# Expert results scattered with addition into two rows a token instead of plainly into three

### What does this kernel compute?

```python
xn = _layernorm(x)                                   # (16, 512, 128)
# experts
topw, sel = jax.lax.top_k(xn @ Wg, 3)                # 3 of 12 experts a token
cw = sum over the 3 of softmax(topw) * one_hot(sel)
h = gelu(einsum('bsd,edh->ebsh', xn, Wup) + bup)     # 512 hidden
y = einsum('ebsh,ehd->ebsd', h, Wdown) + bdown
ffn = einsum('bse,ebsd->bsd', cw, y)                 # weighted sum of 3 expert results
return x + attention(xn) + ffn
```

### What was edited?

The expert results of a token go into two rows of `y_rows`, and the scatter adds to what the row holds. Tiles with an even number add to one row, those with an odd number to the other. The rows are zeroed by one 512 KB transfer a batch, issued by SyncE in attention. A scatter waits until that of the tile two before has landed. At the end each batch loads two rows a token and makes two additions, in a ring of six buffers.

```diff
-Y_RING = 5
+Y_RING = 6
-    put("result", K * (p + P * np.arange(NT)[None, :]))
+    put("result", 2 * (p + P * np.arange(NT)[None, :]))
-    y_rows = nc.dram_tensor("y_rows", (T * K + PT * P * PR, D), F32, kind="Internal").ap()
+    y_rows = nc.dram_tensor("y_rows", (2 * (T + PT * P * PR), D), F32, kind="Internal").ap()
-    y_t = y_rows[0:T * K, :].rearrange("(b c p k) d -> b p c (k d)", c=CH, p=P, k=K)
+    y_t = y_rows[0:2 * T, :].rearrange("(b c p u) d -> b p c (u d)", c=CH, p=P, u=2)
+    y_zero_t = y_rows[0:2 * T, :].rearrange("(b p q) d -> b p (q d)", p=P, q=2 * CH)
...
             def stage_b(b):
                 last = known(b, B - 1)
+                if known(b, 0):
+                    sp.wait_ge(zero_rows_set, 1)
+                sp.dma_start(at(y_zero_t, b), zero_rows[:]).then_inc(y_zeroed, 16)
...
+            pool.wait_ge(y_zeroed, 16 * B)
+
             def stage_c(n):
                 for j in range(LAST if known(n, ROUNDS_C) else RING):
+
+                    if j >= 2:
+                        wait(pool, y_stored[j - 2], stored(n, j - 2) + 16 * blocks(n, j - 2))
+                    else:
+                        wait(pool, y_stored[j + RING - 2], stored(n, j + RING - 2))
                     wait(pool, y_ready, RING * n + j + 1)
...
                         pool.indirect_dma_start(y_rows, bass.IndirectOffsetOnAxis(result_at[j][:, c:c + 1], 0),
-                                                ring_y[j][:, c, :], None).then_inc(y_stored[j], 16)
+                                                ring_y[j][:, c, :], None, compute_op=ALU.add).then_inc(y_stored[j], 16)
...
-                dve.tensor_copy(result_at[j][:, 0:nb], ring_x[j][:, 0:nb, D].bitcast(U32))
+                dve.tensor_scalar(result_at[j][:, 0:nb], ring_x[j][:, 0:nb, D].bitcast(U32), float(j % 2), None, ALU.add)
...
-                for k in range(K):
-                    if k > 0:
-                        dve.wait_ge(combine_step, (K - 1) * b + k)
-                    dve.tensor_tensor(acc, acc, y_got[b % Y_RING][:, :, k, :], ALU.add
-                                      ).then_inc(combine_step if k < K - 1 else combined, 1)
+                for u in range(2):
+                    if u > 0:
+                        dve.wait_ge(combine_step, b + 1)
+                    dve.tensor_tensor(acc, acc, y_got[b % Y_RING][:, :, u, :], ALU.add
+                                      ).then_inc(combined if u > 0 else combine_step, 1)
```

More of the change, by code:

```diff
@@ L109, in constant_table @@
     put("minus_half", -0.5)
-    put("result", K * (p + P * np.arange(NT)[None, :]))
+    put("result", 2 * (p + P * np.arange(NT)[None, :]))
     put("pad", p + P * np.arange(PT)[None, :])
-    put("pad_row", T * K + (p + P * (np.arange(PT * PR)[None, :] // PR)) * PR + np.arange(PT * PR)[None, :] % PR)
+    put("pad_row", 2 * (T + (p + P * (np.arange(PT * PR)[None, :] // PR)) * PR + np.arange(PT * PR)[None, :] % PR))
     put("expert", np.arange(E)[None, :])
@@ L222, in build @@
         place = sb("place", [P, NT])
+        zero_rows = sb("zero_rows", [P, 2 * S])
         result_at = [sb(f"result_at{j}", [P, MT // P], U32) for j in range(RING)]
@@ L256, in build @@
         res_c, norm_c = (fin[:, u * S:(u + 1) * S].rearrange("p (c d) -> p c d", d=D) for u in range(2))
-        y_got = [big[:, j * S * K:(j + 1) * S * K].rearrange("p (c k d) -> p c k d", k=K, d=D) for j in range(Y_RING)]
+        y_got = [big[:, j * S * 2:(j + 1) * S * 2].rearrange("p (c u d) -> p c u d", u=2, d=D) for j in range(Y_RING)]
         first_consts_loaded = sem("first_consts_loaded")
@@ L276, in build @@
         step = sem("step")
+        zero_rows_set, y_zeroed = sems("zero_rows_set y_zeroed")
         picks_ready, ranks_done, ranks_read, gaps_ready, exp_ready, scattered = sems(
@@ L451, in load_y @@
                     sp.wait_ge(combined, b - Y_RING + 1)
-                sp.dma_start(y_got[b % Y_RING][:].rearrange("p c k d -> p c (k d)"), y_t[b]).then_inc(y_back[b % Y_RING], 16)
+                sp.dma_start(y_got[b % Y_RING][:].rearrange("p c u d -> p c (u d)"), y_t[b]).then_inc(y_back[b % Y_RING], 16)
             def store_out(b):
@@ L486, in _ @@
                 if b == 3:
+                    pool.memset(zero_rows[:], 0.0).then_inc(zero_rows_set, 1)
                     for c in range(SLOTS_B):
@@ L534, in _ @@
                 pool.wait_ge(scattered, 16 * (PT + NT * k))
-                pool.tensor_scalar(big_rows[:, :, D].bitcast(I32), const("result"), float(k), None, ALU.add
-                                   ).then_inc(result_rows_set, 1)
+                if k == 0:
+                    pool.tensor_scalar(big_rows[:, :, D].bitcast(I32), const("result"), 0.0, None, ALU.add
+                                       ).then_inc(result_rows_set, 1)
                 if k > 0:
                     pool.tensor_copy(big_rows[:, :, D + 1], choice_w[:, :, k]).then_inc(result_rows_set, 1)
-                pool.wait_ge(result_rows_set, 3 + 2 * k)
+                pool.wait_ge(result_rows_set, 3 + k)
                 for t in range(NT):
```

### Where does the old version spend its time?

The page is one execution under the profiler, slowest core; times in us unless marked ns, Lnnn a source line. Parts: engine busy times, 40 slices in busy tenths (PEclk is TensorE's granted clock), DMA queues, the critical chain, the costliest instruction groups (busy, mean ns, idle before and its releaser), DMA issues.

```text
span 803.8 us, 30611 instructions
## 1 busy us (share of the span) xinstructions
PE 721.6 (90%) x10929; PEld 661.5 (82%) x10929; DVE 476.1 (59%) x1498; ACT 369.9 (46%) x991; POOL 478.2 (59%) x586
## 2 busy tenths in 40 slices
PE   2995999999999999998999999999999999999400
PEld 2774988898898888897999999999999999999400
DVE  5979566666666666684444444555555545553386
ACT  4793445445454545453444444444444444444200
POOL 4333877777767777723866666666666666665400
PEclk9997999999999999999999999999999999999855
DMA  6531333333333333327787777788888777777599
GB/s 202 183 119 41 117 88 96 93 79 98 90 88 96 79 95 96 93 63 251 236 263 259 256 254 255 255 254 256 257 257 254 257 254 255 256 258 234 166 379 355
DMA packets 138483, 151.39 MB, mean 188 GB/s; under 512 B 50576, under 2 KB 115232, under 8 KB 138448
## 3 DMA queue, kind: packets, MB, share of 16 engines
q1 hardware_dynamic: 125520, 123.78, 50.5%
q0 software_dynamic: 12928, 27.17, 9.5%
HBM read 111.15 MB, written 39.73 MB: 188 GB/s over the span
## 4 chain that ended last, share of the span: by engine, by line
PE 64%; DMA 13%; SPq 11%; DVE 5%; issue 5%; ACT 2%; POOL 1%; POOLq 0%; ACTq 0%
PE bank L744 22%; PE e_banks L733 12%; PE bank L733 10%; SPq L336 7%; DMA kept_v<-v_sb 7%; DMA big<-y_rows 4%; PE e_banks L614 3%; PE bank L599 3%; PE e_banks L722 3%; PE bank L691 2%; PE bank L686 2%; SPq L326 2%; PE bank L698 2%; PE bank L604 1%; ACT big L777 1%
## 5 line engine op out<-in xcount | busy, mean ns | idle before, releaser
L554 POOL DMA_INDIRECT y_rows<-route_buf,result_at x203 | 198.7, 979 | 58.8 <-issue 56.8
L541 POOL DMA_INDIRECT rows_sorted<-big,pos_slot x192 | 187.2, 975 | 61.6 <-issue 60.8
L744 PEld LDWEIGHTS bank<-ring_w_all,energy_sb 128*128 128x128 f32 x1624 | 197.2, 192 | 4.7
L744 PE MATMUL bank<-ring_w_all,energy_sb 128*128 128x128 f32 x1624 | 199.6, 275 | 0.0
L892 ACT ACTIVATE energy_sb<-e_banks,ring_w_all 128x256 f32<-128x256 f32 (+1 forms) x228 | 94.0, 466 | 112.9 <-PE e_banks L733 111.8
L1219 DVE COPY result_at<-route_buf 128x2 uint32<-128x2 uint32 (+1 forms) x113 | 21.1, 187 | 186.1 <-PE bank L744 186.1
L1087 DVE TENSOR_TENSOR energy_sb<-e_banks,cst 128x640 f32<-128x640 f32 x128 | 99.6, 820 | 52.7 <-PE e_banks L614 49.7
L892 ACT ACTIVATE energy_sb<-bank,ring_w_all 128x256 f32<-128x256 f32 (+1 forms) x224 | 83.2, 434 | 87.8 <-PE bank L733 87.0
L733 PE MATMUL e_banks<-silu,ring_w_all 128*128 128x256 f32 (+1 forms) x456 | 105.4, 374 | 0.1
L733 PE MATMUL bank<-silu,ring_w_all 128*128 128x256 f32 (+1 forms) x448 | 89.3, 342 | 0.0
L733 PEld LDWEIGHTS e_banks<-silu,ring_w_all 128*128 128x128 f32 x456 | 80.8, 190 | 8.6 <-issue 0.2
(11 more groups left out here) (133 smaller groups left out, 924.1 us busy)
## 6 DMA issues: line engine op xcount, KB each, us to landing
ring_w_all<-experts SPq DMA_DIRECT2D x113, 578.0 KB, 3.8
big<-y_rows SPq DMA_DIRECT2D x16, 768.0 KB, 8.2
route_buf<-rows_sorted SPq DMA_DIRECT2D x90, 130.0 KB, 3.6
ring_w_all<-x SPq DMA_DIRECT2D x16, 256.0 KB, 2.8
kept_T<-ring_w_all SPq DMA_DIRECT2D x16, 256.0 KB, 2.1
xt<-kept_T SPq DMA_DIRECT2D x64, 64.0 KB, 2.0
kept_v<-v_sb SPq DMA_DIRECT2D x64, 64.0 KB
vmask<-kept_v SPq DMA_DIRECT2D x256, 16.0 KB
```

The source lines that it names most:

```text
L541: pool.indirect_dma_start(rows_sorted, bass.IndirectOffsetOnAxis(pos_slot[:, k, t:t + 1], 0), big_rows[:, t, :], None).then_inc(scattered, 16)
L554: pool.indirect_dma_start(y_rows, bass.IndirectOffsetOnAxis(result_at[j][:, c:c + 1], 0), ring_y[j][:, c, :], None).then_inc(y_stored[j], 16)
L744: mm = pe.matmul(bank[6 + j % 2][:, c * D:(c + 1) * D], hid[j % 2][:, f, c * P:(c + 1) * P], ring_w[j][:, W_DOWN + f * D:W_DOWN + (f + 1) ...
```

### How fast was the old version?

| what | value |
| --- | --- |
| time, median of 3 (lowest to highest) | 822.22 us (810.94 to 825.97) |
| profiled execution: time, span | 805.6 us, 803.8 us |
| TensorE busy, share of the span | 721.6 us, 90% |
| VectorE, ScalarE, GpSimd busy | 59%, 46%, 59% |
| loads `big<-y_rows` | 16 of 768 KB |
| stores of the result | 16 of 256 KB |
| scatters `y_rows<-route_buf` | 203, 979 ns of GpSimd each |
| first issue of a `y_rows` load | 756.4 us from the start |
| SyncE waiting for `kept_v`, 110 to 340 us | 57.8 us in 42 waits |

### Did it help?

The kernel now needs 9.9% more time.

The changed kernel takes 901.42 us (median of 4, 888.0 to 906.76), the kernel before 818.31 us beside it (median of 4, 810.94 to 825.97). The ratio is 1.0986, with a 95% interval of 1.0884 to 1.1088: slower by a tenth. The forecast was 813 us, between 797 and 850.

The account below looks back on a forecast made before the run. The prediction took TensorE to bound the expert stage and transfers the last 47 us. From 822.2 us it took 11.5, added 2 for attention and about 1 for the last landing: 813.5, stated as 813 us, between 797 and 850.

Parts of the forecast that it names:

- the end is bound by transfers: Last 47 us, from the first y_rows load: full DMA engines set the time; 16.8 MB becoming 12.6 MB saves some 11.5 us.
- The third addition on VectorE: At the end of the kernel: the addition that falls away was already hidden, VectorE being busy 6 to 8 us in 10.
- the zeroing in attention: In attention: one more SyncE issue and 512 KB a batch; the issue falls into a wait, 2 us allowed in all.
- the last scatter's landing: A term of the likeliest case: about 1 us added for the landing of the last scatter.
- the sum of one link: Expert stage: 6.8 us a link available, 5.8 us for a plain scatter, leaving about 1.0 us to hide the addition.
- The estimate for the addition: Expert stage: adding in a scatter, which must also read the row, costs 0.5 to 1.5 us a link.
- the 5.8 us: Expert stage, link of a plain scatter: 2.9 us of GpSimd plus 2.9 us to land.
- The 2.9 us of GpSimd: Expert stage: GpSimd's part of a plain link, from the first instruction to the end of the second issue.
- The strongest way to the other side: Expert stage: addition lengthens a link by 1.8 us, 0.8 too much, three times in 18 rounds: 43 us, kernel 854 us.

### Why was the prediction wrong?

The main cause of the 9.9% is the chain of adding scatters. Each waits for the landing of the one two tiles before. From the head of one tile to the head of the tile two after it, a link of the chain, this took 8.5 to 9.1 us in four links in a row, and 8.4 us in the mean of the expert stage, where TensorE needs 6.8 for two tiles. Neither half does it alone. With plain scatters, all waits kept (one of a token's three results is then overwritten), the kernel took 0.9926 of the time before (0.9895 to 0.9956). With additions into three rows a token and no waits it took 1.0312 (1.026 to 1.0365), and with additions into three rows and a wait for the tile three before 1.0315 (1.0259 to 1.0372). Only the kernel with both, additions and a distance of two, took 1.0986.

Point by point:

- That the end is bound by transfers, and a quarter fewer bytes save 11.5 us, was right in kind and a little large: from the first load to the end it went from 47.4 to 37.6 us, 9.8 us, and to the same 37.6 us with plain scatters. The third addition on VectorE was hidden, as said: with the DMA engines full, VectorE is busy for 11.35 of the 21 us from 880 to 901 us.
- That the zeroing in attention costs 2 us in all was right: the zeroing alone gave a ratio of 1.0041 (0.9996 to 1.0086), with the expert stage 2.1 us later in the trace.
- About 1 us for the last scatter's landing was right for the transfer itself: the last one landed 3.27 us after the start of its issue instead of 2.28. But the start of the loads moved by 13.4 us behind TensorE's last matmul, because GpSimd had fallen behind; that term was missing.
- The step that failed is the sum of one link: 5.8 us for a plain one, 1.0 us to spare, an estimated 0.5 to 1.5 us for the addition, so that the chain just fits or is a little too long. The mechanism was named, its size was not. The estimate for the addition was taken from no run. A plain link that waits measured 6.55 and 6.87 us: there was nothing to spare. The four links with addition have a mean of 8.85 us, the two plain ones of 6.71, so the addition cost some 2.1 us. About 1.1 us of that is GpSimd's: an issue takes 1.55 us instead of 0.98, twice a tile. The rest is later landing.
- In the 5.8 us two errors partly cancelled, which was luck. The 2.9 us of GpSimd went to the end of the second issue, but the time to landing counts from that issue's start, so its 0.96 us are in the sum twice. And the landing was the median of a kernel whose scatters do not wait, 2.9 us, where from the second issue to the next head it took 4.60 and 4.92 us in the kernel with plain scatters that do. That median stands on few scatters: the trace tells the landing of 34 of the 183, all of the same one of the six tiles of a round.
- The strongest way to the other side was this very chain, priced at 854 us with 0.8 us too much a link. From 459.4 to 738.9 us the changed kernel has 122 blocks of 128 rows, 2.29 us a block, 25.2 us a round of eleven and 8.4 us a link. That is 1.6 us too much, three times in 18 rounds: 86 us, where the stage and its backlog grew by 88. (This is the stage's own pace counted in links; that the links set it is shown by the three other kernels named at the start of this section.)
- Two slips in the sums are of no weight: a quarter of 47 us is 11.8 us, and the terms as given add up to 813.7 us.

The trace shows the way from the late landing to TensorE. VectorE waits 176 us for result buffers whose scatters have not landed, hands TensorE its next input late, and TensorE is busy 275 of 310 us where it was busy all 310.

Whether the waits could have been left out with two rows a token was not tried. The Trainium skill, "DMA: Bandwidth & Descriptors", section "Rules for kernel authors", says that an accumulating transfer reads its destination and writes it later, so a write to the same bytes in between is lost, and that one must wait for the earlier one's semaphore. No run here shows such a loss; the run without waits gave each choice its own row.

What stays open is how the added landing time divides between reading the row, the larger number of packets and the queue behind the other scatters, and whether plain scatters land later because they wait, or land as late in other tiles of the kernel before.

### What carries over to other kernels?

An addition in memory turns independent stores into a chain: work out the whole link (wake-up, issue, landing under load) against the pace of the bound engine times the distance of the wait, and take the link from a kernel that waits, since here the sum of medians was 5.8 us where two links of waiting plain scatters showed 6.5 to 6.9. Look where a duration begins before adding it: the time to landing held the issue. Price the issue on GpSimd for the new kind of transfer as well: with 0.57 us more a scatter GpSimd worked without a pause and fell behind TensorE even without waits. And set the gain beside the risk first: less traffic at the end was worth 9.8 us, while 1.6 us too much in a link met 54 times was worth 86.

### What did the hardware show that was not expected?

An adding scatter has more packets. The queue of GpSimd in the kernel before, and then in the changed one (packets, MB, share of 16 engines):

```profile
q0 software_dynamic: 12928, 27.17, 9.5%
```

```profile
q0 software_dynamic: 35664, 27.17, 19.1%
```

The bytes counted are the same, the packets are 22,736 more, which is 112 for each of the 203 scatters of 128 rows. With 32 packets for each of the 395 plain scatters and 144 for each of the two larger ones that fill padding rows, the first figure comes out exactly; with 144 for each adding one, so does the second. That split fits the totals; no view shows it scatter by scatter. The queue's share of the span doubled, and with additions and no waits the DMA engines were at 0.99 in the expert stage, against 0.79 with plain scatters, at about the same 250 GB/s.

The issue of an adding scatter on GpSimd has a median of 1.55 us with and without waits, against 0.98 for a plain one. The Trainium skill, "DMA: Bandwidth & Descriptors", section "Anatomy of one DMA — SWDGE (gpsimd) path", fits a transfer from this queue as 2.0 us and its bytes at 436 GB/s, an estimate of 2.15 us for the 64 KB here. The plain scatter's shortest landing, 2.2 us, agrees; the adding one's, 3.3 us at the shortest in the changed kernel and 6.1 in the median, does not, and the measurement decides.

The profiled execution of the changed kernel ran its first matmuls slowly: between 20 and 40 us TensorE is busy throughout in both kernels at the granted clock 1.00 (the 2.4 GHz level), but gets through 100 matmuls before and 68 in this execution, with a median of 273 and of 421 ns for the transposes. In order, the kernel before and this execution:

```profile
20.00:40.00 20.00, 20.00 (x100) 14.78 (x101) 19.45 (x151) 14.37 (x39) 7.46 (x13) 1.00 0.59 185
```

```profile
20.00:40.00 20.00, 20.00 (x68) 14.85 (x68) 15.59 (x116) 11.20 (x31) 6.60 (x12) 1.00 0.48 149
```

With plain scatters instead of adding ones, and the same program in this phase, it was 100 matmuls again. So nothing points to the change for the 10.4 us; what caused them is not known.
